# A graph kernel: the edge of each node to itself moved into the dense tiles of its block, with three small reorderings

**Profiler page.** One profiled execution on the slowest core, in us unless ns is written; L12 is line 12 of the kernel. 1 busy time (PEld: TensorE's weight loads), 2 busy tenths in 40 slices (PEclk: granted clock), 3 DMA queues, 4 the chain that ended last, 5 costly groups with the idle time before them and its releaser, 6 DMA issues.

```text
span 7755.1 us, 171446 instructions
## 1 busy us (share of the span) xinstructions
PE 4767.6 (61%) x54765; PEld 4234.3 (55%) x54844; DVE 4537.4 (59%) x12020; ACT 2578.4 (33%) x8926; POOL 3450.1 (44%) x3472
## 2 busy tenths in 40 slices
PE   4555554556577777776646665666566566656665
PEld 3444444455436666665536655566566556555665
DVE  4555554444424444444147775777577757776776
ACT  1111111244410000000005653556365536554564
POOL 4777776644327766661004332343233323333332
PEclk6555556677656667676877776777677667766776
DMA  5111111255422222222543323232332333233332
GB/s 195 24 23 23 24 23 21 43 120 115 109 103 82 66 78 69 73 69 71 179 125 83 84 77 52 76 83 69 59 83 75 61 68 84 80 47 79 81 84 37
DMA packets 524391, 581.03 MB, mean 75 GB/s; under 512 B 333405, under 2 KB 404754, under 8 KB 501810
## 3 DMA queue, kind: packets, MB, share of 16 engines
q1 hardware_dynamic: 416434, 483.69, 20.5%
q0 software_dynamic: 107776, 95.21, 8.9%
HBM read 427.12 MB, written 151.50 MB: 75 GB/s over the span
## 4 chain that ended last, share of the span: by engine, by line
PE 26%; DVE 24%; issue 12%; DVEq 11%; ACT 9%; POOL 9%; DMA 7%; SPq 2%; ACTq 0%; POOLq 0%
ACT room L1345 6%; PE bank L1060 6%; POOL cells L763 6%; PE bank L1041 4%; DVE room L2036 3%; DVE acc L2062 3%; PE bank L1142 3%; DVE room L2047 2%; DVEq L2063 2%; POOL rows L783 2%; DMA room<-dense 2%; ACT rel_more L1362 2%; DVEq L1774 2%; DMA rows<-table,at 2%; PE bank L1071 1%
## 5 line engine op out<-in xcount | busy, mean ns | idle before, releaser
L783 POOL DMA_INDIRECT rows<-table,at x1600 | 1558.7, 974 | 2942.9 <-ACT at L1319 1633.7
L1142 PE MATMUL bank<-zp,pick 128*128 128x66 bf16 x27375 | 1071.9, 206 | 236.5 <-ACT room L1333 122.7
L1142 PEld LDWEIGHTS bank<-zp,pick 128*128 128x128 fp8e4 x27375 | 1054.2, 106 | 289.5 <-issue 282.0
L1345 ACT ACTIVATE room<-room,exE 128x64 f32<-128x64 f32 x4625 | 1124.9, 392 | 16.5 <-DVEq L2063 16.5
L763 POOL DMA_INDIRECT cells<-chunkA,chunk_at x806 | 842.1, 1045 | 396.4 <-issue 293.0
L1164 PE MATMUL bank<-rel_more,hot 128*128 128x162 f32 x2600 | 654.6, 439 | 266.1 <-ACT rel_more L1362 266.1
L1164 PEld LDWEIGHTS bank<-rel_more,hot 128*128 128x128 f32 x2600 | 620.5, 301 | 273.5 <-issue 144.2
L1116 PE MATMUL bank<-newmax,edge_y 128*128 128x2 f32 x540 | 131.8, 349 | 670.5 <-DVEq L2130 670.5
L1116 PEld LDWEIGHTS bank<-newmax,edge_y 128*128 128x128 f32 x540 | 120.2, 310 | 704.2 <-DVEq L2130 704.2
L2036 DVE TENSOR_TENSOR room<-room 128x1458 f32<-128x1458 f32 x625 | 461.9, 739 | 39.4
L1333 ACT COPY room<-bank 128x462 f32<-128x462 f32 x750 | 332.5, 508 | 350.8 <-PE bank L1142 349.9
(11 more groups left out here) (378 smaller groups left out, 9572.1 us busy)
## 6 DMA issues: line engine op xcount, KB each, us to landing
pick<-picks SPq DMA_DIRECT2D x150, 1168.0 KB, 6.8
room<-dense SPq DMA_DIRECT2D x75, 800.0 KB, 4.3
attrE<-attrs SPq DMA_DIRECT2D x125, 314.5 KB, 2.8
picks<-pick SPq DMA_DIRECT2D x25, 1168.0 KB, 4.5
rows<-table,at POOLq DMA_INDIRECT x1600
est<-sortedA SPq DMA_DIRECT2D x165, 150.0 KB, 5.0
dense<-room SPq DMA_DIRECT2D x25, 832.0 KB, 3.6
dense<-room SPq DMA_DIRECT2D x25, 768.0 KB, 3.6
```

The costliest lines, as they stand in the source:

```text
L783: nc.gpsimd.indirect_dma_start(buffer[:, t, 0:width], None, table, bass.IndirectOffsetOnAxis(ap=index[:, t:t + 1], axis=0)).then_inc(lande ...
L1142: mm = nc.tensor.matmul(unit_at[p][u][:, k * GW:(k + 1) * GW], pick[p][:, n, :], zp[:, t // RANKS * GROUP + half, part * GW:(part + 1) * G ...
L1345: ins = nc.scalar.activation(inner[:, 0:FEAT, t], rowsE[p][:, t, 0:FEAT], ACT.Copy, scale=exE[p][:, t * HEADS + 1:t * HEADS + 2])
```

**Timings so far.**

| what | before |
|---|---|
| time, median of three | 7778.17 us |
| the profiled execution's own time | 7756.81 us |
| its span | 7755.1 us |
| TensorE, matmul busy | 4767.6 us (61%) |
| VectorE busy | 4537.4 us (59%) |
| ScalarE busy | 2578.4 us (33%) |
| GpSimd busy | 3450.1 us (44%) |
| start of the first and of the last attention layer (L1971) | 4031.2 and 7008.8 us |
| two neighbouring steps with blocks, from L2129 at 5209.44 to L2129 at 5260.28 us | 50.84 us |
| VectorE, ScalarE and TensorE busy between 5199 and 5250 us | 40.35, 30.03 and 32.79 us |

**Computes.**

```python
def _gat_layer(x, src_f, dst_f, edge_attr_full, W, b, eW, eb, att):
    edge_emb = (edge_attr_full @ eW.T + eb).reshape(-1, HEADS, C)
    xt = x @ W
    x_j = xt[src_f].reshape(-1, HEADS, C) + edge_emb
    x_i = xt[dst_f].reshape(-1, HEADS, C)
    alpha = (jnp.concatenate([x_i, x_j], axis=-1) * att[None]).sum(-1)
    alpha = jax.nn.leaky_relu(alpha, 0.2)
    amax = jax.ops.segment_max(alpha, dst_f, num_segments=N)[dst_f]
    ex = jnp.exp(alpha - amax)
    denom = jax.ops.segment_sum(ex, dst_f, num_segments=N)[dst_f] + 1e-16
    return jax.ops.segment_sum(x_j * (ex / denom)[..., None], dst_f, num_segments=N).mean(axis=1) + b

src_f = jnp.concatenate([edge_index[0], arange(N)])     # + one edge to itself per node
dst_f = jnp.concatenate([edge_index[1], arange(N)])
edge_attr_full = jnp.concatenate([edge_attr, zeros((N, 16))])
for l in range(5):
    h = _gat_layer(h, ...)
    if l < 4: h = relu(h)
```

**Patch.** The self edge becomes tile 38 of each block (`TS = TPB + 1`). Its attributes are constants set once, its part of the score comes once per layer from `vec`, and its source row is copied from `tbl` by ScalarE inside `kept`. `a_max` is now simply the maximum over the block's 38 tiles, and `dropE`, `keepE`, `maxE` and `topE` go. The block numbers of a step and the next are read into registers behind the first head's product; the copy `tgt_q` moves there too and has its own semaphore. At a layer's start the loads of the first two blocks are issued ahead of the weights, the ReLU comes behind the attention vector's copy, and TensorE runs `across` before the fetch of block 1.

```diff
+        TS = TPB + 1
-        valE = room[:, 0:VALE].rearrange("p (h t c) -> p h t c", h=HEADS, t=TPB)
-        inner = room[:, TPB * AW:VALE].rearrange("p (c t) -> p c t", t=TPB)
+        valE = room[:, 0:VALE].rearrange("p (h t c) -> p h t c", h=HEADS, t=TS)
+        inner = room[:, TS * AW:VALE].rearrange("p (c t) -> p c t", t=TS)
...
             with sp.Fori(0, LAYERS) as l:
+                for p in range(2):
+                    load_block(l, p, p)
                 sp.wait_ge(s_lwfree, l + 1)
...
                 sp.dma_start(table3.rearrange("(b p) c -> p b c", p=P), tbl[:]).then_inc(s_tab3, 16)
-                for p in range(2):
-                    load_block(l, p, p)
...
             def of_rows(number):
                 pe.wait_ge(g_Tc, number + 1)
+                pe.wait_ge(g_tgt, number + 1)
...
                 of_rows(steps)
+                across(steps)
                 fetched(1, 1, range(0, FETCH))
-                across(steps)
...
                             act.wait_ge(e_val1, l * NB + b + 1)
+                            nc.scalar.copy(rowsE[p][:, TPB, :], tbl[:, bass.ds(b, 1), :].rearrange("p a c -> p (a c)"))
...
-                    nc.scalar.activation(exE[p][:], argE[p][:], ACT.Exp)
-                    nc.scalar.activation(keepE[p][:], dropE[p][:], ACT.Exp).then_inc(e_ex, 1)
+                    nc.scalar.activation(exE[p][:], argE[p][:], ACT.Exp).then_inc(e_ex, 1)
...
-                    for t in range(TPB):
+                    for t in range(TS):
                         ins = nc.scalar.activation(inner[:, 0:FEAT, t], rowsE[p][:, t, 0:FEAT], ACT.Copy,
                                                    scale=exE[p][:, t * HEADS + 1:t * HEADS + 2])
...
-                V.tensor_scalar(h[:], h[:], 0.0, None, ALU.max)
                 dve.wait_ge(s_lw, l * 64 + 64)
                 V.tensor_copy(att_b[:], wide(att[:], P)).then_inc(s_attb, 1)
+                V.tensor_scalar(h[:], h[:], 0.0, None, ALU.max)
+                dve.drain()
+                V.tensor_copy(tbl[:, :, 0:FEAT], h[:])
                 dve.wait_ge(s_vec, l + 1)
...
-                V.tensor_tensor(tmp_v, tgt_v, tbl[:, :, FEAT:FEAT + HEADS], ALU.add)
-                dve.drain()
-                V.tensor_tensor(tmp_v, tmp_v, vec[:, 0:HEADS, AW - 1].unsqueeze(1).broadcast_to([P, NBK, HEADS]), ALU.add)
+                for p in range(2):
+                    V.tensor_copy(partE[p][:, TPB * HEADS:TS * HEADS], vec[:, 0:HEADS, AW - 1])
...
-                V.scalar_tensor_tensor(a_max[:], a_tmp[:], 0.2, a_tmp[:], ALU.mult, ALU.max)
...
-                    V.tensor_reduce(maxE[:], al.rearrange("p t h -> p h t"), AX_X, ALU.max)
-                    dve.drain()
                     mx = a_max[:, bass.ds(b * HEADS, HEADS)]
-                    V.tensor_tensor(topE[:], mx, maxE[:], ALU.max)
+                    V.tensor_reduce(mx, al.rearrange("p t h -> p h t"), AX_X, ALU.max)
                     dve.drain()
                     V.tensor_tensor(argE[p][:].rearrange("p (t h) -> p t h", h=HEADS), al,
-                                    topE[:].unsqueeze(1).broadcast_to([P, TPB, HEADS]), ALU.subtract)
-                    V.tensor_tensor(dropE[p][:], mx, topE[:], ALU.subtract)
-                    dve.drain()
-                    dve.sem_inc(e_arg, 1)
-                    V.tensor_copy(mx, topE[:])
+                                    mx.unsqueeze(1).broadcast_to([P, TS, HEADS]), ALU.subtract).then_inc(e_arg, 1)
...
                     dve.sem_inc(e_summed, 1)
-                    hb = h[:, bass.ds(b, 1), :].rearrange("p a c -> p (a c)")
-                    for hd in range(HEADS):
-                        a = acc[:, bass.ds(b * (HEADS * AW) + hd * AW, FEAT)]
-                        V.scalar_tensor_tensor(a, hb, keepE[p][:, hd:hd + 1], a, ALU.mult, ALU.add)
-                        d = acc[:, bass.ds(b * (HEADS * AW) + (hd * AW + AW - 1), 1)]
-                        V.tensor_tensor(d, d, keepE[p][:, hd:hd + 1], ALU.add)
...
-                    next_blk = targets(n + 1, 1 - p)
+                    places(n + 1, 1 - p)
                     below_max(first + n, p)
                     if cells_too:
-                        weighed_cells(n, p)
+                        first_product(n, p)
+                    blk, next_blk = block_at(n), block_at(n + 1)
+                    targets(next_blk)
+                    if cells_too:
+                        attributes_cells(n, p)
                     dve.wait_ge(g_ex, ahead)
...
-                    add(block_at(n), l * pairsA * 2 + i * 2 + p, ahead, p)
+                    add(blk, l * pairsA * 2 + i * 2 + p, ahead, p)
```

More of the change, by code:

```diff
@@ L151, in gnn_kernel @@
         spread = acc[0:FEAT, 0:SC * P]
-        VALE = HEADS * TPB * AW
-        ROWE = TPB * GW
+        TS = TPB + 1
+        VALE = HEADS * TS * AW
+        ROWE = TS * GW
         room = sb("room", [P, VALE + 2 * ROWE])
-        valE = room[:, 0:VALE].rearrange("p (h t c) -> p h t c", h=HEADS, t=TPB)
-        inner = room[:, TPB * AW:VALE].rearrange("p (c t) -> p c t", t=TPB)
+        valE = room[:, 0:VALE].rearrange("p (h t c) -> p h t c", h=HEADS, t=TS)
+        inner = room[:, TS * AW:VALE].rearrange("p (c t) -> p c t", t=TS)
         inner_v = inner.rearrange("p c t -> p t c")
@@ L244, in gnn_kernel @@
         pick = [a[:].bitcast(FP8).rearrange("p (n e) -> p n e", e=P) for a in pick_d]
-        attrE = [sb(f"attrE{p}", [P, TPB, ATT_W]) for p in range(2)]
+        attrE = [sb(f"attrE{p}", [P, TS, ATT_W]) for p in range(2)]
         EUNIT = 7
@@ L252, in gnn_kernel @@
         part_st = [room[:, 2 * EB + p * SC * TPB:2 * EB + (p + 1) * SC * TPB] for p in range(2)]
-        partE = [sb(f"partE{p}", [P, TPB * HEADS]) for p in range(2)]
+        partE = [sb(f"partE{p}", [P, TS * HEADS]) for p in range(2)]
         assert 2 * EB + 2 * SC * TPB <= VALE and TPB * GP // 2 <= 2 * ROWE
@@ L314, in gnn_kernel @@
         keep = [sb(f"keep{p}", [P, HEADS]) for p in range(2)]
[L315 to L322, removed]
+        scoreE = sb("scoreE", [P, TS * HEADS])
+        alphaE = sb("alphaE", [P, TS * HEADS])
+        argE = [sb(f"argE{p}", [P, TS * HEADS]) for p in range(2)]
+        exE = [sb(f"exE{p}", [P, TS * HEADS]) for p in range(2)]
         HW = HEADS * AW
@@ L477, in gnn_kernel @@
         g_T = sem("g_T")
+        g_tgt = sem("g_tgt")
         g_Tc = sem("g_Tc")
@@ L618, in picks_out @@
                 sp.dma_start(parts[bass.ds(b * P, P), :], part_st[p]).then_inc(s_attrst[p], 16)
-                sp.dma_start(attrs[bass.ds(b * P, P), :], attrE[p][:].rearrange("p t f -> p (t f)")
+                sp.dma_start(attrs[bass.ds(b * P, P), :], attrE[p][:, 0:TPB, :].rearrange("p t f -> p (t f)")
                              ).then_inc(s_attrst[p], 16)
@@ L694, in load_block @@
                 sp.wait_ge(e_partfree, l * NB + b + 1)
-                sp.dma_start(partE[p][:], parts[bass.ds(b * P, P), bass.ds(l * (TPB * HEADS), TPB * HEADS)]
+                sp.dma_start(partE[p][:, 0:TPB * HEADS], parts[bass.ds(b * P, P), bass.ds(l * (TPB * HEADS), TPB * HEADS)]
                              ).then_inc(e_part[p], 16)
                 sp.wait_ge(e_attrfree, l * NB + b + 1)
-                sp.dma_start(attrE[p][:].rearrange("p t f -> p (t f)"), attrs[bass.ds(b * P, P), :]
+                sp.dma_start(attrE[p][:, 0:TPB, :].rearrange("p t f -> p (t f)"), attrs[bass.ds(b * P, P), :]
                              ).then_inc(e_attr[p], 16)
             with sp.Fori(0, LAYERS) as l:
+                for p in range(2):
+                    load_block(l, p, p)
                 sp.wait_ge(s_lwfree, l + 1)
@@ L1254, in turned @@
                                ebuf[p][:, :, C_SCORE:WA].rearrange("p t (l h) -> p t l h", h=HEADS))
-                nc.scalar.copy(attrE[p][:, :, 0:EDGE_F + 1], ebuf[p][:, :, 0:EDGE_F + 1]).then_inc(s_packed, 1)
+                nc.scalar.copy(attrE[p][:, 0:TPB, 0:EDGE_F + 1], ebuf[p][:, :, 0:EDGE_F + 1]).then_inc(s_packed, 1)
                 act.wait_ge(s_pickst[p], b * 8 + (16 - 8 * p))
@@ L1436, in _ @@
             V.memset(row_loc[:], -1.0)
+            V.memset(a_max[:], 0.0)
+            for p in range(2):
+                V.memset(attrE[p][:, TPB, 0:EDGE_F], 0.0)
+                V.memset(attrE[p][:, TPB, EDGE_F:ATT_W], 1.0)
             V.memset(srcL[:], float(PAD_NODE))
@@ L1976, in _ @@
                 dve.drain()
-                V.tensor_copy(tbl[:, :, 0:FEAT], h[:])
                 tgt_v = a_tgt[:].rearrange("p (b h) -> p b h", h=HEADS)
-                tmp_v = a_tmp[:].rearrange("p (b h) -> p b h", h=HEADS)
                 for c in range(2 * HEADS):
@@ L2006, in scored_cells @@
                     V.tensor_tensor(sc, partE[p][:].rearrange("p (t h) -> p t h", h=HEADS),
-                                    tgt.unsqueeze(1).broadcast_to([P, TPB, HEADS]), ALU.add)
+                                    tgt.unsqueeze(1).broadcast_to([P, TS, HEADS]), ALU.add)
                     dve.drain()
@@ L2015, in scored_cells @@
```

(34 more changed lines are left out.)

**Forecast.** Two nearly equal chains, VectorE alone and one through TensorE and ScalarE, were taken to bound the layers' steps; 212 us from 125 steps plus 50 from layer starts, together 262 us, gave 7516 us, between 7420 and 7625.

**Outcome.** The edit saved 3.1% of the run time.

| | before | after |
|---|---|---|
| time, median | 7777.91 us | 7530.11 us (7527.22 to 7542.19) |
| ratio, 95% interval | | 0.9685 [0.9672, 0.9699] |
| span of the profiled execution | 7755.1 us | 7525.5 us |
| attention layers: from the first copy to `vec` to the end | 3717.4 us | 3493.8 us |
| one layer (from one copy to `vec` to the next, mean of four) | 743.97 us | 699.16 us |

The change made the kernel 3.15% faster, 248 us by the medians. The two profiled executions are 229.6 us apart, 223.6 of them inside the layers.

The account below looks back on a forecast made before the run.

Parts of the forecast that it names:

- Two chains: Steps with blocks: VectorE alone, and one-hot matrices through TensorE and ScalarE back to VectorE, run neck and neck; savings need both.
- The size of the steps' saving: Steps with blocks in the five layers: about 1.7 us less a step, 212 us in 125 steps.
- the mix: Steps with blocks: net 2.2 us saved on VectorE's chain and 1.4 us on ScalarE's, taken together as about 1.7 us.
- forecast to lose 1.3 us: Behind VectorE's reduction L2062: self edge's four small operations and perhaps half the register loads' idle time go, about 1.3 us.
- Ahead of the one-hot matrices 0.65 us was forecast: Before L2085, with 0.87 us idle and a 0.17 us copy a step: about 0.65 us go.
- What the self edge's tile costs ScalarE: ScalarE's chain in each step takes on a row copy of about 0.3 us and a 38th activation of 0.24 us.
- The start of a layer: At each layer's start, savings from selection matrices, `across`, ReLU and small operations: 10 us a layer, 50 in all.
- the 6 us for the selection matrices: Layer's start: their 12.55 us load leaves the chain, but the table's split still runs some 7 us: 6 us saved.
- the 2 us for `across`: Layer's start: `across` ahead of the 7.13 us fetch gives perhaps 2 us, the maxima product still waiting for that fetch.
- The term of 2 us for the ReLU and three small operations: Layer's start: the ReLU behind the copy and three small operations give 2 us more.
- The way to a slower kernel: Second head's stride of 38 values slows ScalarE's activations by 80 ns each, 3.0 us a step: about 7900 us.

**Why the prediction was right in time, and where its reasons were off.**

**What was measured, and its main cause.** The kernel went from 7777.91 to 7530.11 us, a ratio of 0.9685 [0.9672, 0.9699]; the forecast was 7516 us with a range of 7420 to 7625. The main cause is that the block numbers' register loads (about 0.31 us each on VectorE's queue with 0.2 us of register operations behind it, twice a step) and the small copy `tgt_q` moved behind a product of VectorE's that runs 2.6 us. Put alone into the kernel before, they gave 7583.89 us, a ratio of 0.9742, and took a steady step from 25.41 to 23.90 us. With this part alone undone in the changed kernel, the time went back to 7729.22 us (0.9931) and the step to 25.23 us.

**Two chains, and a saving counts only where both get it: right.** The loads sat where both chains pass, between the second head's reduction and TensorE's transposes. That is why 1.5 us of loads and copy gave 1.5 us a step. The self edge as a tile took work from VectorE's chain and put some on ScalarE's, and it brought 0.19 us a step: with the loads in their old places the changed kernel's step was 25.23 us against 25.41.

**The size of the steps' saving: right in sum, in part by luck.** 1.7 us a step was forecast, 212 us in all; the steady step fell by 1.71 us, 214 us in 125. Together with 50 us for the layers' starts the forecast came to 262 us. The layers got 223.6 us shorter by the profiles, 38 us less than forecast, nearly all of it missing at the starts. The forecast time came nearer to the median (248 us) only by the 18 us between profiles and medians, which no run locates.

**How that sum was made up: partly off.** The prediction gave VectorE's chain 2.2 us, ScalarE's 1.4, and took 1.7 as a mix of the two. In fact the chain over ScalarE binds alone after the change, in every step: VectorE waits 1.00 us a block for it, so VectorE's own chain is down to about 23.7 - 1.0 = 22.7 us, 2.7 us less than the step had. The step that failed is the mix; had the other terms been right, 1.4 us would have come off. The sum came out because the same pieces were mis-sized by about 0.3 us, which is luck. Over the steady steps, the stretch from the end of the second head's reduction to the reduction of `gmax`, forecast to lose 1.3 us, fell from 2.51 to 1.07 us on average, 1.44 us (the odd and the even steps differ: 2.41 and 2.62 us before, 1.03 and 1.11 after). With the loads in their old places it was 1.77 us, so the four operations of the self edge make 0.74 us of it and the loads 0.70. Ahead of the one-hot matrices 0.65 us was forecast: the idle time fell from 0.87 to 0.20 us with the copy's 0.17 us gone too, 0.84 us. On ScalarE's chain the tile cost 0.25 us for the copy, 0.24 for the activation and 0.09 for the longer reduction, 0.58 us: it took back most of what those four operations had given, which leaves about the 0.19 us measured. The pieces add up to 1.44 + 0.84 - 0.58 = 1.70 us, against the fall of 1.71.

**What the self edge's tile costs ScalarE: right in size, and binding.** About 0.3 us for the row copy and 0.24 us for the 38th activation were forecast. The copy takes 0.25 us; with it moved into a time in which ScalarE waits for TensorE, the step fell from 23.70 to 23.44 us and the kernel to 7511.52 us (0.9647). The changed kernel thus left 0.26 us a step lying in where it put a copy. The copy has 66 values a partition and took 246 ns; an activation of 64 adds 1154.8 / 4750 = 243 ns. The Trainium skill, "VectorE: DVE Perf Modes", section "The TRN2 errata — SBUF-src ops pay a fixed extra latency per instruction", says that VectorE and ScalarE pay a fixed extra cost per instruction on operands read from SBUF, which weighs most on small operations. VectorE's copies in this trace agree that small ones are dear: 2 values a partition (`tgt_q`) took 163 ns, 1664 (`tbl`) 1027 ns. How much of that is the extra cost no run here shows.

**The start of a layer: wrong, 10 us forecast, about 3 measured.** From the copy to `vec` to the first subtraction below the maximum it went from 49.25 to 46.63 us, of which 1.03 us is the copy of the table that now runs ahead of the first point. Two steps failed, the 6 us for the selection matrices and the 2 us for `across`. The load of the selection matrices did leave the chain, and the first fetch began 8 us after the table's store and not 13 us (5447.36 - 5439.43 against 5547.23 - 5533.93). But behind it stood another wait that the prediction did not price: the store of the table (10.8 us to landing before, 11.3 after), then ten gathers of about 1.25 us each from issue to issue, then the landing of the last. The first scores started 27.6 us after the table's store, and 29.6 us before, so 2 us of the 6 could come through; VectorE's wait for the rows grew from 2.25 to 7.52 us (times of the third layer). The term of 2 us for the ReLU and three small operations was off too. The ReLU had run while the weights were still being loaded: the copy behind it waited another 0.18 us for them, and from the layer's last `h` to the copy to `vec` it was 7.39 us before and 7.26 after. The three small operations stood ahead of a wait of 6.85 us for the first fetch. What came off there is the table's copy, 1.03 us, which moved into TensorE's work ahead of `vec`.

**`across` ahead of the fetch: forecast as a gain of 2 us, by the traces a loss of 3.** `across` is TensorE's transposes of the list's scores for the maxima. The 7.13 us fetch was read off the chain of waits as a cost. In the kernel before it began at 5562.78 us, the scores at 5563.52, and VectorE waited 4.67 us behind it for `across`. With the selection matrices there earlier, TensorE is free some 6 us ahead of the scores, and the fetch can run in that wait if it comes first: with the old order it began 5.3 us ahead of the scores, and VectorE's wait for `across` was 0.65 us. Moved behind `across` it runs after that wait, and the maxima product stands behind it: VectorE waited 5.59 us there. With the old order alone restored, a layer's start took 41.35 us and not 46.63. The first step gave 2.1 us back (24.60 against 22.48), and the layers together were 14.7 us shorter by the trace, 2.9 us each. The first step got longer because the next ten gathers bind too: in it VectorE waited 3.11 us for their rows (third layer), a wait that the later start had hidden. The medians (ratio 0.9666 [0.9653, 0.9679]) do not separate the two kernels by themselves.

**The way to a slower kernel: did not happen.** A stride of 38 values in place of 37 left ScalarE's activation at 395 ns (392 before).

**Left open.** What the earlier load of the first blocks brings by itself was not measured alone, nor the new places of the ReLU and the table's copy; together with the order of `across` they are the 2.6 us of a layer's start. Also open are 18 us by which the medians differ more than the two profiles do.

**What to carry to other kernels.**

When two chains through different engines are nearly as long, look first for time where both pass, even if no instruction is busy there: register loads on VectorE's queue showed here as "issue" idle time ahead of a small operation, and cost almost nothing (0.13 us a step) once they were issued behind a long instruction that was already running. Work moved from one engine's chain to the other's is worth only what the second can bear, and there its place in the stream matters as much as its length. Before an item is moved off the chain of waits, ask which wait stands right behind it, here the gathers from a table that had only just been stored, and what ran in the shadow of that wait.

**What the runs showed of the hardware that was not expected.**

- Reading one block number into a register held VectorE's queue for 0.31 us, and the operations on the register right behind it for 0.21 us more (medians of 265 loads of the kernel before: 306 and 211 ns). Twice a step, that is more than a product over 128 x 640 values takes (0.83 us). Issued behind a product of 2.69 us, two of them left 16.4 / 126 = 0.13 us of idle time a step.
- The store of the node table at a layer's start, 858 KB, took 10.8 us to land before and 11.3 us after, though the loads of the selection matrices were no longer issued behind it (only the smaller loads of `est` were). The DMA engines were busy for 90% or more of nearly every slice of that time, after the change at 220 to 230 GB/s for the first 2 us and mostly at 65 to 210 behind them; some 3370 of the packets were of under 512 bytes. The Trainium skill, "DMA: Bandwidth & Descriptors", section "Why small descriptors are slow (HBM only)", says that each packet carries a fixed overhead that weighs most on small ones. The rows agree so far: in the kernel before, right after the store had landed, the other loads, whose packets were of 2.6 KB on average, moved 350 to 420 GB/s at about the same busy share. No run here changed the packets' size.
